# Attention output turned four token tiles at a time and projected two at a time

## The edit

`turn_a` and `wo` of one tile in every block are replaced, in the fast plan, by `turn_a4` and `wo2`. In blocks 4, 8, ..., 28 all four tiles of a group are turned by four transpositions into one bank and copied in one piece of 128 x 512; in each of the two blocks that follow, two tiles are projected into one bank and added in one piece of 128 x 256. The fourth block of each group has neither. Behind the last block, the four remaining tiles take one `turn_a4` and two `wo2` in place of four of each. `aT` grows from two tiles to four, and `rst` now lies in the memory of `w_rows`.

```diff
-    for K in range(NB + 4):
+    for K in range(NB + 1):
...
-        out = (lambda a, c: ([("turn_a", K - 4, a)], [("wo", K - 4, c)]) if K >= 4 else ([], []))
+        n = K - 4 - K % 4
+
+        def out(a, c):
+            turn_a = [("turn_a4", n, a)] if K % 4 == 0 and K >= 4 else []
+            return turn_a, [("wo2", n + 2 * (K % 4) - 2, c)] if K % 4 in (1, 2) and K >= 4 else []
...
-        if K >= NB:
-
-            n = K - 4
-            turn_o = [(kind, m, 0) for kind, m, _ in turn_o]
-            items = evac + turn_o + [("turn_a", n, 0)] * (K == NB) + [("turn_a", n + 1, 0)] * (n + 1 < NB) + [("wo", n, 0)]
+        if K == NB:
+
+            items = evac + [("turn_o", K - 1, 0), ("turn_a4", n, 0), ("wo2", n, 0), ("wo2", n + 2, 0)]
...
-        rst = sb("rst", [P, BT, 2 * HEADS])
+        rst = w_rows[:, 0:2, :].rearrange("p a (t h) -> p (a t) h", h=2 * HEADS)
...
-        aT = sb("aT", [P, 2, P])
+        aT = sb("aT", [P, 4, P])
...
+                elif kind == "turn_a4":
+                    ins = dve.tensor_copy(aT[:, :, :], src.rearrange("p (t d) -> p t d", d=D))
+                elif kind == "wo2":
+                    ins = dve.tensor_tensor(X[:, n:n + 2, :], src[:, 0:2 * D].rearrange("p (t d) -> p t d", d=D),
+                                            X[:, n:n + 2, :], ALU.add)
...
-                        if part == 0 and ("wo", 4 * q + 3) in pl.event:
+                        if part == 0 and ("wo2", 4 * q + 2) in pl.event:
+                            dve.wait_ge(aux_read, pl.event["wo2", 4 * q + 2] + 1)
+                        elif part == 0 and ("wo", 4 * q + 3) in pl.event:
...
+                elif kind == "turn_a4":
+                    pe.wait_ge(aux_read, pl.event["turn_o", n + 3] + 1)
+                    for j in range(4):
+                        mm = pe.transpose(dst[:, j * P:(j + 1) * P], att8[:, (n + j) % 8, :], ident[:, :])
+                elif kind == "wo2":
+                    pe.wait_ge(aux_read, pl.event["turn_a4", n - n % 4] + 1)
+                    for j in range(2):
+                        mm = pe.matmul(dst[:, j * D:(j + 1) * D], aT[:, n % 4 + j, :], w_o[:, :], start=True, stop=True)
...
-                for K in range(NB, NB + 4):
-                    fills(pl, pl.blocks[K + 1])
+                fills(pl, pl.blocks[NB + 1])
```

More of the change, by code:

```diff
@@ L363 @@
 PREFIX = Plan(first_batch(), lambda i, kind, n: 7)
-FAST = Plan(fast_plan(), lambda i, kind, n: 6 + i % 2 if kind in ("turn_a", "wo") and n >= NB - 4 else 7, PREFIX)
+FAST = Plan(fast_plan(), lambda i, kind, n: 6 + i % 2 if kind in ("turn_a4", "wo2") and n >= NB - 4 else 7, PREFIX)
 GENERAL = Plan(general_plan(), lambda i, kind, n: 6 + i % 2, PREFIX)
```

## What the kernel has to compute

```python
x = x + 0.5 * ffn(layernorm(x), Wr, br, W1, b1, W2, b2)
x = x + attn(layernorm(x), Wq, Wk, Wv, Wo, qn_w, kn_w)
x = x + 0.5 * ffn(layernorm(x), Wr, br, W1, b1, W2, b2)

def attn(x, ...):
    q, k = rms_norm(proj(Wq), qn_w), rms_norm(proj(Wk), kn_w)
    v = proj(Wv)
    out = einsum('bhnm,bhmd->bhnd', softmax(einsum('bhnd,bhmd->bhnm', q, k) * Dh ** -0.5), v)
    return out.transpose(0, 2, 1, 3).reshape(B, N, D) @ Wo.T
```

## Where the time went without the edit

| | |
|---|---|
| median of three runs | 937.12 us |
| profiled execution, its time | 934.6 us |
| profiled execution, its span | 932.8 us |
| PE busy | 797.6 us (86%) |
| ACT busy | 748.7 us (80%) |
| DVE busy | 460.4 us (49%) |
| mean granted TensorE clock | 0.977 |
| the exponentials (L1357) | 512, 474.4 us busy, 23.9 us idle before them |
| the chain that ended last | PE 52%, ACT 21%, DVE 13%, issue 10% |

### Profiler output for the unedited kernel

How to read it: one execution, slowest core, us unless ns; L and a number is a source line. 1 busy time by engine, 2 the same in 40 slices (tenths; PEclk the granted TensorE clock), 3 DMA queues, 4 the chain that set the end, 5 groups by cost and what they waited for, 6 DMA issues and landing times.

```text
span 932.8 us, 16514 instructions
## 1 busy us (share of the span) xinstructions
PE 797.6 (86%) x5445; PEld 422.7 (45%) x5445; DVE 460.4 (49%) x1739; ACT 748.7 (80%) x1019; POOL 339.2 (36%) x405
## 2 busy tenths in 40 slices
PE   3629999988688988889889888999889879999992
PEld 3527888866521222222222222222212268888881
DVE  7576322465557385323655545434443457422463
ACT  1417888845489989999999999999999947888881
POOL 3677777535601120000210002100570424775552
PEclk9999999999889999999999999999999979999996
DMA  8423433312101000000000000005111012432424
GB/s 248 116 81 87 129 90 84 114 36 68 31 19 46 2 1 1 2 1 1 2 1 2 1 1 2 1 5 177 39 53 26 30 41 59 128 92 81 149 81 136
DMA packets 65098, 52.78 MB, mean 57 GB/s; under 512 B 7846, under 2 KB 58839, under 8 KB 65008
## 3 DMA queue, kind: packets, MB, share of 16 engines
q1 hardware_dynamic: 55920, 34.73, 13.5%
q0 software_dynamic: 9088, 16.94, 5.6%
HBM read 29.56 MB, written 23.90 MB: 57 GB/s over the span
## 4 chain that ended last, share of the span: by engine, by line
PE 52%; ACT 21%; DVE 13%; issue 10%; POOL 1%; DMA 1%; ACTq 0%; SPq 0%; POOLq 0%; DVEq 0%
ACT arena L1357 21%; PE psum L1429 13%; PE psum L1442 12%; PE psum L1532 10%; PE psum L1518 4%; PE psum L1461 3%; PE psum L1494 2%; PE psum L1408 2%; PE psum L1417 2%; PE psum L1472 1%; PE psum L1489 1%; DVE oT L1051 1%; DVE X L1004 1%; POOL chosen_y L777 1%; PE psum L1467 1%
## 5 line engine op out<-in xcount | busy, mean ns | idle before, releaser
L1357 ACT ACTIVATE arena<-psum 128x1024 f32<-128x1024 f32 x512 | 474.4, 1126 | 23.9 <-PE psum L1518 23.6
L1532 PE MATMUL psum<-arena,V 128*16 128x512 f32 x2048 | 270.5, 600 | 14.4 <-DVE oT L1051 13.8
L769 POOL DMA_INDIRECT sorted_x<-XN,dest x128 | 124.4, 972 | 147.0 <-DVE dest L932 109.2
L1330 ACT ACTIVATE arena<-psum,arena 128x256 f32<-128x256 f32 x312 | 138.4, 474 | 32.2 <-PE psum L1429 32.0
L1429 PE MATMUL psum<-arena 128*128 128x256 f32 x624 | 153.1, 390 | 1.6 <-ACT arena L1322 0.9
L1442 PE MATMUL psum<-arena 128*128 128x256 f32 x624 | 150.4, 384 | 0.0
L1518 PE MATMUL psum<-weights 32*128 32x512 f16 x1024 | 101.9, 388 | 43.9 <-ACT arena L1357 38.9
L777 POOL DMA_INDIRECT chosen_y<-own,y_at x108 | 105.8, 980 | 81.2 <-DVE own L1028 56.0
L1429 PEld LDWEIGHTS psum<-arena 128*128 128x128 f32 x624 | 115.7, 196 | 16.5 <-DVE arena L1021 2.3
L1442 PEld LDWEIGHTS psum<-arena 128*128 128x128 f32 x624 | 115.0, 194 | 13.9
L786 POOL TENSOR_TENSOR sq<-qk 128x256 f32<-128x256 f32 x32 | 19.8, 618 | 221.1 <-DVE V L1105 221.1
(11 more groups left out here) (174 smaller groups left out, 761.8 us busy)
## 6 DMA issues: line engine op xcount, KB each, us to landing
xs<-sorted_x SPq DMA_DIRECT2D x78, 130.0 KB, 2.2
weights<-chosen_y SPq DMA_DIRECT2D x5, 1024.0 KB, 5.3
weights<-in_L_ffn_W_dram SPq DMA_DIRECT2D x2, 2048.0 KB, 8.9
weights<-in_L_ffn_W_dram SPq DMA_DIRECT2D x16, 256.0 KB, 6.4
sorted_x<-zeros SPq DMA_DIRECT2D x23, 130.0 KB, 5.4
X<-in_L_attn_x_dram SPq DMA_DIRECT2D x8, 256.0 KB, 4.3
sorted_x<-XN,dest POOLq DMA_INDIRECT x128, 2.3
weights<-chosen_y SPq DMA_DIRECT2D x1, 2048.0 KB, 8.4
```

Source lines behind the costliest of these rows:

```text
L769: pool.indirect_dma_start(xs_dram, bass.IndirectOffsetOnAxis(ap=dest[:, k, i:i + 1], axis=0), XN[:, i, :], None).then_inc(scattered[G.g], 16)
L1330: act.activation(hid[:, N % 2, c, :], bank[c][:, 0:ST], ACT.Relu, bias=wbuf[:, N % 2, B1_AT + c:B1_AT + c + 1]).then_inc(relu_done, 1)
L1357: act.activation(probs[:, u % PSLOTS, :], psum[:, at:at + 2, :].rearrange("p b n -> p (b n)"), ACT.Exp, scale=UNSCALE).then_inc(exp_done, 1)
L1532: mm = pe.matmul(bank[6][32 * j:32 * j + VW, :], V[:, b % 2, c, 4 * g + j, :], probs[:, u % PSLOTS, j % 2 * 512:(j % 2 + 1) * 512], start= ...
```

## On the chip

About level: a run takes 0.35% less time than it did.

The change takes the median from 937.58 us to 934.67 us (20 runs of each): a ratio of 0.9965, 95% interval 0.9956 to 0.9974, which is 2.4 to 4.1 us. The forecast was 933.8 us. The two profiled executions don't show it: both have a span of 932.8 us. The one before took 934.6 us, as fast as the fastest of its kernel's 20 runs (934.64 us), and the one after took 934.6 us too, which is its kernel's median. So the comparison of the two traces has to be made gap by gap, and an end-to-end difference of spans would mislead. Lines have moved: the exponentials are L1367, the products with the values L1550, the copy of bank 6 L1054.

The account below looks back on a forecast made before the run. ScalarE's exponentials bound attention, with time lost only in its gaps. Savings 1.2 + 0.8 + 0.5 - 0.2 + 1.0 = 3.3 us off 937.1 gave 933.8 us, range 931.3 to 936.3 us.

Parts of the forecast that it names:

- main mechanism: Ahead of blocks 12 and 20: VectorE, freed of projections in blocks 11 and 19, closes most of both gaps, 1.2 and 0.8 us.
- what block 4 would give: The 2.29 us gap behind block 4: 0.5 us saved, as late query and key transposition still holds VectorE back.
- jobs taken out of blocks without a gap are worth nothing: Attention blocks between two ScalarE gaps: TensorE waits for ScalarE, so removing transpositions and projections there gains nothing.
- the bank that the wider copies hold longer: Bank 7: new gap of about 0.8 us in each of seven groups, boundary gaps stay, 941.7 us; slower given 5%.
- the four transpositions in blocks 8 and 16: Behind two wide projections: about 0.65 us where one transposition took 0.33, costing about 0.1 us each time.
- The tail: Behind the last attention block: 3.1 us for 4.1, so 1.0 us less and the second expert stage starts earlier.

## Afterwards

### Why the prediction was right, and what it missed

The prediction was 933.8 us, the measured median 934.67 us for 937.58 before. Its main mechanism is shown, but that its sum came out near the measurement is in part luck: a term that it did not have and a loss that it did not see nearly cancel.

Attention runs in 32 blocks, each four heads times 512 queries, eight to a batch. At the start of a block TensorE can't go on until VectorE has copied the last block's result out of a PSUM bank, and ScalarE then stands idle if the copy is late.

**The main cause: VectorE's order at the batch boundary.** The prediction said that in attention only the idle times of ScalarE (its gaps) cost time, and that the change closes those ahead of blocks 12 and 20, because in blocks 11 and 19 VectorE no longer waits for a projection before it takes the reciprocal square roots of the next batch. That held. With all transpositions and projections left as they were, and VectorE's addition of the projection merely put behind the square roots in those two blocks, the kernel took 934.05 us beside 937.91 us before: as much gained as by the whole change. With the change made but a pair of projections put back into those two blocks, it took 937.42 us beside 937.96 us, and gaps of 1.71 and 1.19 us were back. Neither the smaller number of jobs nor TensorE's lighter load explains the gain. The prediction took 2.0 us of the 2.3 us of gap (1.41 and 0.90); the trace shows all 2.3 gone. It called these two and the 2.29 us ahead of block 5 ScalarE's longest gaps, which holds only from 300 us on: at the start of block 2 there is one of 1.37 us, which the change leaves alone.

**The term that was missing: the clock.** The prediction priced a gap by its length. A gap in which TensorE idles for 1.7 to 2.6 us can be followed by a fall of its granted clock to half for some microseconds, in one execution and not in the next. Then TensorE is the slower engine: the score products of a step and its products with the values took 0.61 + 1.91 us instead of 0.39 + 1.05, beside 1.94 us for the two exponentials. ScalarE lost 2.85 us at block 12 in a trace with a fall and 1.41 us in one without. The trace of before on which the prediction rests had no fall at any of these block starts and took 934.6 us, the low end of its kernel's times; its median was 3 us higher. With useless products filling TensorE's waits at blocks 5, 12 and 20, the gaps there unchanged, the kernel before took 935.22 us beside 937.96 us. That closing two gaps of 2.3 us together gave 3.9 us fits this. It is not shown by itself: the interval of the 3.9 us is 2.3 to 5.5, and the waits at blocks 12 and 20 were not filled without the one at block 5. Between two traces without a fall at these places the same two gaps were worth 2.4 us.

**The step that failed: what block 4 would give.** The prediction counted 0.5 us for the gap behind block 4, where it saw that the late turning of queries and keys would still hold VectorE. It was 2.29 us before; with the change in the blocks and the old end it was 1.99 us, so 0.3 us were won, as TensorE's wait there went from 2.59 to 2.29 us. In the profiled execution of the whole change the clock fell behind that wait, and gaps of 2.45 and 0.99 us followed each other.

**The loss that was not seen: block 25.** The prediction's argument was that jobs taken out of blocks without a gap are worth nothing, and it looked for losses only in the bank that the wider copies hold longer. But block 25 puts VectorE's choice of experts for the second expert stage (the pick) behind one of its jobs by position: behind `turn_a` before, and now behind `wo2`, which comes a step later. VectorE waited 3.27 us for it before it began to pick, TensorE then waited 1.35 us for the pick, and block 25 became 15.00 us long instead of 13.61. With the pick put in front it is back to 13.61 us, and the kernel took 933.15 us. The prediction also gave 0.1 us each to the four transpositions in blocks 8 and 16; the runs of twelve exponentials there are 11.16 and 11.17 us for 11.11, so 0.06.

**The tail.** The prediction gave 1.0 us for one round of transpositions and two of projections in place of four rounds. From the end of the last division to the end of the last addition, the four traces with the old end took 3.92 to 4.44 us, the four with the new end 3.18 to 4.09 us: 0.7 us less on the mean. From the same point to the end of the program it is 1.0 us less (184.1 to 184.9 us, and 182.9 to 184.7). The spread is in part the clock's: in the profiled execution of the change it had fallen just before the four projections, which took 2.07 us for 1.16 at the full clock, and nothing was left, 4.09 us for 4.12. With only the end changed the ratio was 0.9996, interval 0.9982 to 1.0010, which neither shows 0.7 or 1.0 us nor rules them out.

Put together, with sizes from single traces and so only as a rough account: 3.9 us from the two boundaries, 0.3 from block 4 and 0.7 from the tail, less 1.4 in block 25 and 0.1 in blocks 8 and 16, make 3.4 us for 2.9 us measured.

### What to carry to other kernels

When one engine is nearly saturated, list its gaps and ask for each which job stands in front of the late one in the releasing engine's order; moving one addition behind a chain gave here as much as a rewrite of 64 small jobs. When jobs are regrouped, look up every place that inserts something by position between them: a job that comes a step later holds up all that stands behind it in an engine that works in the order of its list, as VectorE did here for 3.27 us. And before a trace is used as the base of a sum, place its own time within its kernel's times: one at the low end hides costs that most executions pay.

The Trainium skill, Perfetto Trace Analysis, section Optimization Strategy, says to find the gaps on the engine in question within its regime and then what blocks it, and to make that start sooner or finish faster. The traces here agree, with ScalarE busy 97.0 of 100 us between 460 and 560 us: what paid was the start of the copy of bank 6, 1.59 us earlier when only the order was changed, and not a shorter job.

### What the hardware showed

TensorE's granted clock fell to half behind idle times as short as 1.66 us (0.55 between 290 and 293 us, at the start of block 2), 1.71 us (0.72 over the stretch of 450 to 456 us that holds it, at block 12) and 2.29 us (0.57 over 339 to 343 us), and did not fall behind one of 2.59 us in another execution. Products with no purpose, two microseconds of them in a wait of 2.6 us and fewer in two shorter waits, took the median down by 2.7 us; in the one trace of that kernel the clock was granted in full at these places, as it was in the trace of the kernel before, so the medians show their use and not the traces.
